# Expert weights kept split in DRAM instead of in SBUF, for a graph attention and mixture-of-experts kernel

## The edit

Two DRAM tensors of 4 MB each are added. Behind the loads of graphs 8 to 15 (the ninth to the sixteenth) SyncE stores the split W1 and W2 of one expert per graph. Each tile's copy then reads DRAM instead of W1hl or W2hl, and SyncE waits for all 16 stores ahead of the expert stage, where it waited for the split.

```diff
+    w1d = nc.dram_tensor("w1_split", (E, P, 2 * H), F32, kind="Internal").ap()
+    w2d = nc.dram_tensor("w2_split", (E, P, 2 * H), F32, kind="Internal").ap()
...
-            with sp.Fori(E, G - 3, 2) as g:
+            for e in range(E):
+                load_graph(E + e, e)
+                sp.wait_ge(s["w1_lo"], e + 1)
+                sp.dma_start(w1d[e], W1f[:, e * 2 * H:(e + 1) * 2 * H].bitcast(F32)).then_inc(s["weights_stored"], 16)
+                sp.wait_ge(s["w2_lo"], e + 1)
+                sp.dma_start(w2d[e], W2f[:, e * 2 * H:(e + 1) * 2 * H].bitcast(F32)).then_inc(s["weights_stored"], 16)
+            with sp.Fori(2 * E, G - 3, 2) as g:
                 for c in range(2):
                     load_graph(g + c, c)
...
-            sp.wait_ge(s["w1_lo"], E)
-            sp.wait_ge(s["w2_lo"], E)
+            sp.wait_ge(s["weights_stored"], 16 * 2 * E)
...
                 sp.dma_start(W1now[:, i % 2, :, :].rearrange("p k h -> p (k h)").bitcast(F32),
-                             W1f[:, bass.ds(e * (2 * H), 2 * H)].bitcast(F32)).then_inc(w1_in[i % 2], 16)
+                             w1d[bass.ds(e, 1)].rearrange("o p h -> (o p) h")).then_inc(w1_in[i % 2], 16)
...
                 sp.dma_start(W2now[:, i % 2, :, :, :].rearrange("p c k d -> p (c k d)").bitcast(F32),
-                             W2f[:, bass.ds(e * (2 * H), 2 * H)].bitcast(F32)).then_inc(w2_in[i % 2], 16)
+                             w2d[bass.ds(e, 1)].rearrange("o p h -> (o p) h")).then_inc(w2_in[i % 2], 16)
```

More of the change, by code:

```diff
@@ L52 @@
     slots_ready base_ready rows_moved base_init
-    w1_hi w2_hi w1_lo w2_lo
+    w1_hi w2_hi w1_lo w2_lo weights_stored
     ends_ready over_ready ntile_ps ntile_ready weigh_ready ends_ps done_ready past_ready sums_ps
```

## What the kernel has to compute

```python
def gnn(x, adj, W, a):                       # 32 graphs, 256 nodes, 128 features
    h = x @ W
    e = (h @ a[:d, 0])[:, :, None] + (h @ a[d:, 0])[:, None, :]
    e = where(e >= 0, e, 0.2 * e)
    return softmax(where(adj > 0, e, -9e15), axis=2) @ h

def ffn(x, Wg, bg, W1, b1, W2, b2):          # 8192 tokens, 8 experts, hidden 512, top 2
    top_w, top_i = top_k(x @ Wg + bg, 2)
    w = sum(one_hot(top_i, 8) * softmax(top_w)[..., None], axis=1)
    for e in range(8):
        out += w[:, e:e+1] * (gelu(x @ W1[e] + b1[e]) @ W2[e] + b2[e])

x = x + gnn(layernorm(x), adj, W, a)
x = x + ffn(layernorm(x), Wg, bg, W1, b1, W2, b2)
```

## Baseline

| | |
|---|---|
| Median of 3 runs | 571.38 us |
| Profiled execution | 569.17 us, span 567.4 us |
| Busy share PE, DVE, ACT, POOL | 74%, 74%, 57%, 62% |
| Mean granted TensorE clock | 0.895 |
| DMA moved | 102.13 MB, mean 180 GB/s |
| SyncE waits for the adjacency mask (L269) | 136.6 us in 30 waits |
| SyncE waits for scattered rows (L344) | 135.4 us in 33 waits |
| Adjacency loads, first and last issue | 6.6 and 189.1 us, 32 of them |
| GpSimd's W1 split (L441), first and last start | 11.8 and 51.0 us |

### Its profile

The page is one execution under the profiler, slowest core; times in us unless marked ns, Lnnn a source line. Parts: engine busy times, 40 slices in busy tenths (PEclk is TensorE's granted clock), DMA queues, the critical chain, the costliest instruction groups (busy, mean ns, idle before and its releaser), DMA issues.

```text
span 567.4 us, 10347 instructions
## 1 busy us (share of the span) xinstructions
PE 419.8 (74%) x2395; PEld 342.7 (60%) x2395; DVE 420.0 (74%) x1628; ACT 326.2 (57%) x773; POOL 351.0 (62%) x365
## 2 busy tenths in 40 slices
PE   1677877777887664493999999999999999993000
PEld 0555666666666553372788787878777787882000
DVE  2689998999999766673588777878787877882345
ACT  3898887888887844162456565655555565650000
POOL 5535667767767647674376777676776766777100
PEclk9898898889888977598899999999999999998555
DMA  6741434333433854479466666766565656750697
GB/s 193 222 121 42 129 99 102 123 98 102 126 98 100 157 91 146 164 154 216 177 227 224 229 242 227 260 233 236 217 217 213 228 218 231 261 192 1 250 367 271
DMA packets 66920, 102.13 MB, mean 180 GB/s; under 512 B 9159, under 2 KB 45685, under 8 KB 65856
## 3 DMA queue, kind: packets, MB, share of 16 engines
q1 hardware_dynamic: 57792, 84.74, 47.1%
q0 software_dynamic: 9088, 16.94, 9.3%
HBM read 35.64 MB, written 26.93 MB: 110 GB/s over the span
## 4 chain that ended last, share of the span: by engine, by line
PE 39%; POOL 15%; issue 14%; DMA 7%; DVE 4%; ACT 1%; POOLq 1%; SPq 0%; ACTq 0%; DVEq 0%
POOL routed_rows L460 10%; PE bank L628 6%; PE bank L630 5%; PE bank L647 5%; PE bank L649 5%; PE bank L629 5%; PE bank L648 5%; POOL expert_out L475 4%; DMA Wstage<-expert_out 4%; DMA routed_rows<-rows,slot 3%; PE bank L618 3%; PE bank L636 2%; DVE X L1149 1%; DVE X L1151 1%; POOL rows L453 1%
## 5 line engine op out<-in xcount | busy, mean ns | idle before, releaser
L475 POOL DMA_INDIRECT expert_out<-Wstage x156 | 187.0, 1199 | 83.9 <-issue 53.4
L460 POOL DMA_INDIRECT routed_rows<-rows,slot x128 | 129.8, 1014 | 63.4 <-issue 31.4
L786 ACT ACTIVATE Wstage<-bank,bT 128x512 f32<-128x512 f32 x156 | 106.2, 689 | 23.1 <-PE bank L630 20.9
L1121 DVE TENSOR_TENSOR gTl<-Wstage,gTh 128x1024 fp32r<-128x1024 f32 x78 | 96.4, 1236 | 2.7
L1119 DVE CAST gTh<-Wstage 128x1024 fp32r<-128x1024 f32 x78 | 61.3, 786 | 48.7 <-ACT Wstage L786 48.7
L792 ACT ACTIVATE Wstage<-bank,bT 128x512 f32<-128x512 f32 x39 | 26.9, 689 | 99.3 <-PE bank L649 99.3
L628 PE MATMUL bank<-xTh,W1now 128*128 128x512 f32 x156 | 65.6, 421 | 17.2 <-issue 16.9
L647 PE MATMUL bank<-gTh,W2now 128*128 128x512 f32 x156 | 64.8, 416 | 0.0
L630 PE MATMUL bank<-xTh,W1now 128*128 128x512 f32 x156 | 62.4, 400 | 0.0
L629 PE MATMUL bank<-xTl,W1now 128*128 128x512 f32 x156 | 62.0, 397 | 0.0
L649 PE MATMUL bank<-gTh,W2now 128*128 128x512 f32 x156 | 61.4, 394 | 0.0
(11 more groups left out here) (149 smaller groups left out, 970.3 us busy)
## 6 DMA issues: line engine op xcount, KB each, us to landing
W1now<-W1hl SPq DMA_DIRECT2D x39, 512.0 KB
W2now<-W2hl SPq DMA_DIRECT2D x39, 512.0 KB, 3.8
Wstage<-routed_rows SPq DMA_DIRECT2D x39, 260.0 KB, 2.8
adj_sb<-in_adj_dram SPq DMA_DIRECT2D x32, 256.0 KB
Wstage<-expert_out SPq DMA_DIRECT2D x8, 1024.0 KB, 9.0
X<-in_x_dram SPq DMA_DIRECT2D x32, 128.0 KB
Wstage<-in_L_ffn_W_dram SPq DMA_DIRECT2D x16, 256.0 KB, 4.5
out_dram<-X SPq DMA_DIRECT2D x8, 512.0 KB, 6.9
```

The lines of the kernel that those rows point to most:

```text
L460: pool.indirect_dma_start(xs, bass.IndirectOffsetOnAxis(ap=slot[:, b, t, k:k + 1], axis=0), rows[:, b, t, k, :], None).then_inc(rows_sent[ ...
L475: pool.indirect_dma_start(ytok, bass.IndirectOffsetOnAxis(ap=xt[:, b, q, D + 1:D + 2].bitcast(I32), axis=0), ys[:, i % YRING, q, :], None, ...
L786: nc.scalar.activation(g_sb[:, c, :], U[c][:], ACT.Gelu, bias=bT[:, bass.ds(e * C + c, 1)]).then_inc(s["gelu_done"], 1)
L1121: dve.tensor_tensor(gTl[:, b, c, :], g_sb[:, c, :], gTh[:, b, c, :].bitcast(F32), ALU.subtract).then_inc(s["g_lo"], 1)
```

## Expected

TensorE was taken to set the pace in the expert stage and VectorE to stay the limit in the graph stage. 571.4, plus 1 for the stores, plus 0 to 2 for later weight landings, gave 573 us, range 565 to 584.

## Measured

The edit cost 3.0% of the run time.

The changed kernel takes 589.58 us (median of 4 runs, 584.65 to 589.81), the kernel before on the same chip 571.92 us: the ratio is 1.0296 (95% interval 1.0228 to 1.0365). The profiled execution took 584.65 us, the fastest of them, with a span of 582.9 us; the others took 589.5 us and more, none of them has a profile, and where their further 5 us go stays open.

What follows compares the result with a forecast made beforehand.

Steps and rivals of the forecast that it cites:

- the price of a load from DRAM: Expert stage: a DRAM load lands within half a microsecond of one from SBUF; neither sum of gaps changes over 2 us.
- the rate per busy share: Expert-stage DMA engines: 235 / 0.65, about 360 GB/s, said to leave nothing that a slow SBUF source would explain.
- little to spare: W1 load issued at 319.14, first matmul at 324.98 after 0.77 us idle; gaps behind 300 us sum to 6.6 us.
- the strongest way to a slower end: Expert stage: W1 lands 1 us later, about 20 of 33 tiles stall about 0.7 us, 587 us; slower by over 1%: 0.30.
- The stores: Graphs 9 to 16: 16 stores of 512 KB fit at a share near 0.8; 1 us allowed for late loads or row writes.
- The gap behind the row fills: One earlier TensorE gap of 10.4 us behind the eight row fills, claimed to change by no more than 2 us.

## Review

### Why the prediction was wrong

**What was forecast.** 573 us, within 1% of the kernel before, in the belief that a weight load from DRAM lands within half a microsecond of a copy from SBUF. Measured: 589.58 us, 3.0% slower.

**The main cause: W1 arrives about a microsecond later, and there was little slack for it.** With both copies from SBUF the 512 KB of W1 landed 4.3 us after its issue (median, in the kernel that had only the stores added); with W1, W2 or both from DRAM it landed after 5.3 to 5.5 us. TensorE, which sets the pace of the expert stage, waited for W1 in 21 of the tiles behind 300 us for 14.5 us, instead of in 8 for 6.6 us, and each of these waits ended 0.09 us after W1 had landed. The expert stage became 13.0 us longer: 7.9 us of it are this idle time, 1.8 us a longer gap near the start of the stage, and about 3 us are what the additional waits cost beyond their idle time (0.25 us each, as said below). The test that shows it: with DRAM still the source but W1 issued ahead of SyncE's wait for scattered rows, the changed kernel took 567.43 us, at a ratio of 0.9999 to the kernel before instead of 1.0296. The same edit made the kernel before faster too, to a ratio of 0.9867. So the change costs 3.0% without slack for W1 and 1.3% with it, and about 1.7 of the 3.0%, some 10 us, is W1's lateness (the ratios are good to 0.3 to 0.7%).

**The step that failed: the price of a load from DRAM.** The forecast held that a load from DRAM lands within half a microsecond of one from SBUF, and that the gaps therefore change by at most 2 us. Its reason was the rate per busy share, 235 / 0.65 or about 360 GB/s, which leaves no room for a slow SBUF source. That speaks against a DRAM load that lands earlier, not against one that lands later, and the rate is a mean over copies from SBUF, row loads and scatters. No row of the kernel before showed a load of this shape from DRAM in this place, so the half microsecond had no source. The runs showed 1.0 to 1.2 us between the kernels' medians, and 0.8 us (4.6 against 5.4) where before and after are timed from their own semaphore events. The packets show a part of it: the median 4 KB packet is 159 ns from either source, but with a DRAM source 5 to 10% of them take over 300 ns, up to 1.4 us in the changed kernel, and the mean is 185 instead of 162 ns. The Trainium skill, "DMA: Bandwidth & Descriptors", section "Latency and other measured facts", gives the access latency of HBM, which is the chip's DRAM, as "0.2 µs avg, 2 µs at high load"; the long packets here, 0.3 to 1.4 us, lie in that range, which does not show that they are this latency. The same page of the Trainium skill, in "Where 436 GB/s comes from", has the HBM side bind at about 358 GB/s for transfers between HBM and SBUF, which is half of what a stack gives to two cores, and the fabric at 435 GB/s within SBUF. The means here are near both: 4,096 B over 185 ns on 16 engines is 354 GB/s, over 162 ns 405 GB/s. This may be chance: most packets from DRAM take 159 ns, or 412 GB/s, and a plain limit on HBM's rate does not fit the next point.

**Not one load but the burst.** For each tile SyncE issues three transfers in a row, the tile's rows, W2 and W1; they are called the burst here. The forecast thought of each W1 load by itself. With only W2 from DRAM and W1 from SBUF the kernel took 589.17 us (ratio 1.0345) and W1 landed after 5.3 us; with only W1 from DRAM, 585.38 us (1.0295) and again 5.3 us. W1 is issued last, half a microsecond after W2, and ends when the burst ends. Why one DRAM copy costs as much as two is open: the packets' excess over 159 ns per tile comes to about the same sum (0.42 to 0.51 us on each engine), and no run here says what sets that sum.

**The slack was misread.** The forecast saw that loads "arrive with little to spare", bounded the effect by 0 to 2 us, and put a load later by 1 us at about 20 stalls and 587 us, as the strongest way to a slower end. That is what happened; the lateness was the wrong half of the argument. That 587 us comes so near to 589.58 us is in part luck: it adds about 14 us of stalls to a kernel that already had 6.6 us, where 7.9 us of idle time and about 3 us behind it were added, and the expert stage began 2.9 us later. The forecast also left out that a wait costs more than its idle time: a tile with 0.53 us of idle time takes 7.18 us instead of 6.4, and over the 21 waits the mean is 0.25 us beyond the idle time. The idle time is counted from the end of the transposes ahead of it, and in a tile that does not wait the first matmul starts 0.25 us before that end (at 318.13 us, the transposes ending at 318.38 us); this overlap is lost as well.

**The stores.** They were put at 1 us. With the stores alone the kernel took 570.4 us, a ratio of 1.0032 (0.9993 to 1.0072), so about 2 us, with an interval that includes no change. One profile each is at hand: the five kernels that stored all experts began the expert stage there at 242.2 to 245.1 us, the three that did not at 239.0 to 241.3 us, means 3.6 us apart; the granted clock in the graph stage varied between them, so this is no clean price. Right was that they fit, and how full they make the engines: while they ran, the DMA share was 0.79 (60 to 80 us, 272 GB/s) and 0.73 (80 to 100 us, 260 GB/s), where 0.8 and 290 GB/s had been reckoned.

**The gap behind the row fills.** Near the start of the expert stage SyncE once issues eight transfers that fill the ends of the routed rows, and the W1 behind them lands late (12.1 us after its issue before, 13.4 us after the change). TensorE's wait for it was forecast to change by under 2 us; it grew from 10.4 to 12.2 us.

**What the earlier issue of W1 did not hide.** The kernel before with the same earlier issue took 558.45 us (ratio 0.9867, against 0.9999 for the changed kernel with it), so with slack for W1 the change still costs 1.3%: the stores, the gap behind the fills, and row tiles that land late in their turn. The expectation that nothing but the stores would be left was wrong.

### What to carry to other kernels

A source is not exchanged by its bandwidth alone: where a consumer waits for the last byte of a burst, ask how much later that byte may come, and read it from the distance between issue and first use in tiles that did not wait (here 4.2 to 5.5 us, against 5.3 us that a load from DRAM took to land). If the engine that sets the pace has waits of that kind already, added latency is paid at many steps (here 21 of about 32, where it had been 8). A load that stands in an ordered queue behind a wait it doesn't need is best issued ahead of that wait: here this was worth 1.3% to the kernel before and 3.0% to the changed one.

### What the runs showed of the hardware

- Packets of 4 KB took 159 ns at the median whether they read SBUF or DRAM. With a DRAM source in the burst the mean was 185 to 191 ns, by a tail that reached 1.4 us, and 2.0 us with W2 alone from DRAM; with SBUF sources it was 162 to 163 ns and no packet took over 484 ns.
- One transfer of 512 KB from DRAM delayed the SBUF-sourced transfer issued behind it (W1: 5.3 instead of 4.3 us) and also the one issued half a microsecond ahead of it (W2: 4.4 instead of 3.7 us). Two were no worse than one (W1: 5.3 to 5.5 us, ratio 1.0296 against 1.0295 and 1.0345).
- Reading the same 1 MB of DRAM for every tile, instead of one of eight such blocks, gave no earlier landing (W1: 5.5 us, W2: 4.2 us).
- The W2 and W1 transfers of one tile, 256 packets of 4 KB, took 3.3 us from the first packet's start to the last one's end with SBUF sources, and 4.1 us with DRAM sources (medians, kernel before and changed kernel).
- The first matmul of a tile that waited for W1 started 0.09 us after the landing, in every such wait of the two kernels.
